# Expert stage: all low weight parts on VectorE, its other work dealt over eight units

**Trace summary.** The page is one execution under the profiler, slowest core; times in us unless marked ns, Lnnn a source line. Parts: engine busy times, 40 slices in busy tenths (PEclk is TensorE's granted clock), DMA queues, the critical chain, the costliest instruction groups (busy, mean ns, idle before and its releaser), DMA issues.

```text
span 1004.6 us, 15992 instructions
## 1 busy us (share of the span) xinstructions
PE 909.0 (90%) x5950; PEld 828.4 (82%) x5950; DVE 579.3 (58%) x977; ACT 500.9 (50%) x879; POOL 272.8 (27%) x152
## 2 busy tenths in 40 slices
PE   0379999999999999999999999995499999999995
PEld 0368677788888888889999999994499999999995
DVE  2578433342223233323479888886388778788882
ACT  2352422232233223223455555541498888888882
POOL 1364030010001001001334555553313333333333
PEclk9996999999999999999999999997699999999998
DMA  7122977030004102001554555521788888888862
GB/s 217 65 75 87 253 238 201 1 105 0 0 1 144 55 0 62 23 0 46 163 165 137 182 169 170 178 69 43 233 246 232 228 235 237 235 235 241 230 181 32
DMA packets 56045, 135.96 MB, mean 135 GB/s; under 512 B 9491, under 2 KB 26515, under 8 KB 55988
## 3 DMA queue, kind: packets, MB, share of 16 engines
q1 hardware_dynamic: 42242, 105.69, 34.5%
q0 software_dynamic: 12800, 28.50, 11.9%
q10 hardware_dynamic: 946, 1.03, 0.4%
HBM read 105.40 MB, written 29.79 MB: 135 GB/s over the span
## 4 chain that ended last, share of the span: by engine, by line
PE 77%; DVE 13%; DMA 3%; ACT 2%; issue 2%; POOL 1%; SPq 1%; POOLq 0%; ACTq 0%; DVEq 0%
PE bank L1010 24%; PE bank L1012 23%; PE bank L1011 23%; DVE big L738 2%; DVE w_lo L547 2%; DVE h_lo L553 2%; DVE mix L738 2%; DMA cvec<-in_cond_v 2%; PE bank L1075 1%; PE bank L1329 1%; DVE w_lo L564 1%; DMA routed_x<-rows,small 1%; PE bank L1065 1%; ACT w_hi L348 1%; PE bank L1249 1%
## 5 line engine op out<-in xcount | busy, mean ns | idle before, releaser
L553 DVE SCALAR_TENSOR_TENSOR h_lo<-bank,h_hi 128x512 fp32r<-128x512 f32 x192 | 131.9, 689 | 253.9 <-ACT h_hi L353 253.6
L353 ACT ACTIVATE h_hi<-bank 128x512 fp32r<-128x512 f32 x192 | 114.3, 597 | 328.1 <-PE bank L1012 266.9
L1010 PE MATMUL bank<-act_hi,w_hi 128*128 (+2 forms) x528 | 181.2, 343 | 38.1 <-DVE w_lo L564 37.9
L939 POOL TENSOR_TENSOR w_lo<-raw,w_hi 128x1024 fp32r<-128x1024 f32 x42 | 104.5, 2498 | 406.9 <-ACT w_hi L348 406.8
L1010 PE MATMUL bank<-h_hi,w_hi 128*128 128x256 f32 (+1 forms) x528 | 184.9, 350 | 6.1 <-DVE h_lo L569 3.6
L348 ACT ACTIVATE w_hi<-raw 128x1024 fp32r<-128x1024 f32 x172 | 183.6, 1070 | 0.0
L547 DVE TENSOR_TENSOR w_lo<-raw,w_hi 128x1024 fp32r<-128x1024 f32 x130 | 159.9, 1231 | 37.1 <-ACT w_hi L348 35.6
L1012 PE MATMUL bank<-act_hi,w_lo 128*128 (+2 forms) x528 | 178.5, 338 | 0.0
L1011 PE MATMUL bank<-act_lo,w_hi 128*128 (+2 forms) x528 | 178.4, 338 | 0.0
L1011 PE MATMUL bank<-h_lo,w_hi 128*128 128x256 f32 (+1 forms) x528 | 177.7, 337 | 0.0
L1012 PE MATMUL bank<-h_hi,w_lo 128*128 128x256 f32 (+1 forms) x528 | 177.6, 336 | 0.0
(11 more groups left out here) (175 smaller groups left out, 1487.7 us busy)
## 6 DMA issues: line engine op xcount, KB each, us to landing
raw<-in_w_moe SPq DMA_DIRECT2D x92, 512.0 KB, 4.7
raw<-in_w_ex SPq DMA_DIRECT2D x64, 512.0 KB, 3.9
routed_x<-pad_rows POOLq DMA_DIRECT2D x2, 8385.0 KB, 39.9
raw<-in_w_sh SPq DMA_DIRECT2D x12, 512.0 KB, 4.5
big<-routed_x SPq DMA_DIRECT2D x22, 258.0 KB, 4.3
big<-in_moe_b SPq DMA_DIRECT2D x23, 128.0 KB, 4.7
big<-in_xT SPq DMA_DIRECT2D x4, 512.0 KB, 14.4
raw<-in_w_l SPq DMA_DIRECT2D x4, 512.0 KB, 15.5
```

The costliest lines, as they stand in the source:

```text
L353: act.activation(h_hi[:, u % RING, :], bank[u % RING][:, :], ACT.Relu).then_inc(hi, 1)
L553: dve.scalar_tensor_tensor(h_lo[:, u % RING, :], bank[u % RING][:, :], 0.0, h_hi[:, u % RING, :].bitcast(F32), ALU.max, ALU.subtract).then ...
L939: pool.tensor_tensor(w_lo[:, slot, c], raw[:, q, :], w_hi[:, slot, c].bitcast(F32), ALU.subtract)\
L1010: pe.matmul(out, a_hi, b_hi, start=start, stop=False, skip_group_check=True)
```

**Timings so far.**

| what | before |
|---|---|
| median of 3 runs | 1005.58 us (1004.99 to 1006.73) |
| profiled execution | 1006.27 us, its span 1004.6 us |
| PE busy | 909.0 us, 90% of the span |
| DVE busy | 579.3 us, 58% |
| ACT busy | 500.9 us, 50% |
| POOL busy | 272.8 us, 27% |
| mean granted clock of TensorE | 0.963 |
| 600 to 620 us: busy of PE, DVE, ACT, POOL | 19.11, 18.73, 9.47, 10.95 us of 20 |
| w_lo on POOL, L939 | x42, median 2.41 us |
| w_lo on DVE, L547 | x130, mean 1.23 us |

**Task.**

```python
def _L1_cond_ref(hidden_states, type_idx, expert_wi, expert_wo, share_wi, share_wo, gate_vecs, gate_w1, gate_w2):
    ...
    out_a = jnp.einsum('bsf,bfd->bsd', jax.nn.relu(jnp.einsum('bsd,bdf->bsf', hidden_states, expert_wi[idx_a])), expert_wo[idx_a])
    out_b = jnp.einsum('bsf,bfd->bsd', jax.nn.relu(jnp.einsum('bsd,bdf->bsf', hidden_states, expert_wi[idx_b])), expert_wo[idx_b])
    ...
    expert_out = out_a * wa + out_b * wb
    gi = jnp.concatenate([expert_out[:, 0], s0[:, 0], s1[:, 0], s2[:, 0]], axis=-1)
    g = jax.nn.softmax(jax.nn.relu(gi @ gate_w1) @ gate_w2, axis=-1)
    out = expert_out * g[:, 0, None, None] + s0 * g[:, 1, None, None] + s1 * g[:, 2, None, None] + s2 * g[:, 3, None, None]
    return out

def _L1_ffn_ref(x, Wr, W1, b1, W2, b2):
    ...
    logits = jnp.einsum('bsh,eh->bse', x, Wr)
    probs = jax.nn.softmax(logits, axis=-1)
    top_v, top_i = jax.lax.top_k(probs, K)
    top_v = top_v / jnp.sum(top_v, axis=-1, keepdims=True)
    ...
```

**Patch.** In the expert stage VectorE makes all four w_lo quarters, one in each unit, and GpSimd only sends rows (it still makes quarters 2 and 3 of the first expert's weights and of the other stages). VectorE's work in the units of a step:

| unit | before | after |
|---|---|---|
| 0 | w_lo | w_lo, mix part 2 (batch s-2) |
| 1 | experts_sum, w_lo | experts_sum, w_lo |
| 2 | take_logits, likeliest with pick | w_lo |
| 3 | gate_hidden | w_lo, gate_hidden, take_logits, likeliest |
| 4 | w_lo, gate_logits | w_lo, gate_logits, pick |
| 5 | gate_softmax, w_lo | gate_softmax, w_lo, row_weights |
| 6 | mix parts 0, 1, 2 | w_lo, mix part 0 |
| 7 | slots with row weights | w_lo, mix part 1, slots |

On TensorE mix_rows goes from unit 1 to behind gate_experts in unit 2, and the wait for the taken logits goes from gate_experts to gate_second in unit 4. On ScalarE the exponentials of the tops go from unit 3 to unit 4.

```diff
@@ -475,9 +475,8 @@
                         if not (last and k == 1):
 
                             split_hi(W_EX + 2 * s + k + 1, 1 - k, u)
-                    if U == 3 and routes:
+                    if U == 4 and routes:
                         tops_exps(s - 2)
-                    if U == 4 and routes:
                         rows_out(s - 2, routes)
 
             act.wait_ge(x1_out, 32)
@@ -746,10 +745,10 @@
                 linked(logit_step, 1, b)(dve.tensor_reduce(r_max, lg, AX_X, ALU.max))
                 dve.tensor_tensor(r_l, lg, r_max.unsqueeze(2).to_broadcast([P, SUBS, E8]), ALU.subtract).then_inc(logits_taken, 1)
 
-            def likeliest(b, first):
-
-
-                link = linked(likely_step, 5, b)
+            def likeliest(b):
+
+
+                link = linked(likely_step, 2, b)
                 dve.wait_ge(logits_taken, b + 1)
                 link(dve.tensor_scalar(r_l, r_l, EXP_UNDERFLOW, None, ALU.max))
                 for t in range(SUBS):
@@ -759,6 +758,10 @@
                 for t in range(SUBS):
                     last = dve.max_index(r_idx[:, t, :], tops[:, t, :], r_l[:, t, :])
                 link(last)
+
+            def pick(b, first):
+
+                link = linked(pick_step, 3, b)
                 for k in range(CHOICES):
                     last = dve.tensor_tensor(r_pick[k], con[:, C_IOTA:C_IOTA + E8].unsqueeze(1).to_broadcast([P, SUBS, E8]),
                                              r_idx[:, :, k:k + 1].to_broadcast([P, SUBS, E8]), ALU.is_equal)
@@ -771,9 +774,9 @@
                 dve.tensor_tensor(seen[:, 2 * E8:3 * E8], seen[:, E8:2 * E8], r_both[:, 1, :], ALU.add).then_inc(picked_done, 1)
                 dve.wait_ge(picked_done, b + 1)
 
-            def slots(b, first, at=RANK_PS):
-
-                link = linked(slot_step, 4, b)
+            def row_weights(b, first):
+
+                link = linked(weight_step, 2, b)
                 dve.wait_ge(tops_exp, b + 1)
                 link(dve.tensor_tensor(r_max, tops_e[:, :, 0], tops_e[:, :, 1], ALU.add))
                 link(dve.reciprocal(r_max, r_max))
@@ -782,6 +785,10 @@
                 dve.tensor_copy(rows[:, :, :, D].bitcast(I32),
                                 ic[:, bass.ds(SUBS + b * SUBS, SUBS)].unsqueeze(2).to_broadcast([P, SUBS, CHOICES]))
                 dve.tensor_tensor(rows[:, :, :, D + 1], tops_e, r_max.unsqueeze(2).to_broadcast([P, SUBS, CHOICES]), ALU.mult)
+
+            def slots(b, first, at=RANK_PS):
+
+                link = linked(slot_step, 2, b)
                 dve.wait_ge(count_ready, b + 1)
                 dve.tensor_copy(seen[:, 0:E8], seen[:, SUBS * E8:(SUBS + 1) * E8]).then_inc(seen_done, 1)
                 dve.tensor_tensor(r_l, at.rearrange("p (t e) -> p t e", e=E8),
@@ -805,33 +812,43 @@
                         gate_softmax(s - 1)
                     if U == 1 and gates:
                         experts_sum(s - 1)
-                    if experts and u < 2 and not (last and k == 1):
+                    if experts and not (last and k == 1):
                         split_lo(W_EX + 2 * s + k + 1, 1 - k, u)
-                    if U == 2 and routes:
-                        take_logits(s - 2)
-                        likeliest(s - 2, routes == 1)
                     if U == 3 and gates:
                         gate_hidden(s - 1)
+                    if U == 3 and routes:
+                        take_logits(s - 2)
+                        likeliest(s - 2)
                     if U == 4 and gates:
                         gate_logits(s - 1)
-                    if U == 6 and gates:
-                        for n in range(SHARED):
-                            mix_in(s - 1, n, gates == 1)
+                    if U == 4 and routes:
+                        pick(s - 2, routes == 1)
+                    if U == 5 and routes:
+                        row_weights(s - 2, routes == 1)
+                    if U in (6, 7) and gates:
+                        mix_in(s - 1, U - 6, gates == 1)
                     if U == 7 and routes:
                         slots(s - 2, routes == 1)
+                    if U == 0 and routes:
+                        mix_in(s - 2, SHARED - 1, routes == 1)
 
             def expert_tail():
+                mix_in(BATCHES - 2, SHARED - 1, False)
                 take_logits(BATCHES - 2)
-                likeliest(BATCHES - 2, False)
+                likeliest(BATCHES - 2)
+                pick(BATCHES - 2, False)
                 experts_sum(BATCHES - 1)
                 gate_hidden(BATCHES - 1)
                 gate_logits(BATCHES - 1)
+                row_weights(BATCHES - 2, False)
                 slots(BATCHES - 2, False, RANK6_PS)
                 gate_softmax(BATCHES - 1)
                 for n in range(SHARED):
                     mix_in(BATCHES - 1, n, False)
                 take_logits(BATCHES - 1)
-                likeliest(BATCHES - 1, False)
+                likeliest(BATCHES - 1)
+                pick(BATCHES - 1, False)
+                row_weights(BATCHES - 1, False)
                 slots(BATCHES - 1, False, RANK7_PS)
 
             link(dve.memset(seen, 0.0))
@@ -971,17 +988,9 @@
                         pool.indirect_dma_start(out=routed_x, out_offset=bass.IndirectOffsetOnAxis(
                             ap=slot_i[:, k, t:t + 1].bitcast(U32), axis=0), in_=rows[:, t, k, :], in_offset=None).then_inc(sent, 16)
 
-            for s in range(3):
-                for k in range(2):
-                    split_set(W_EX + 2 * s + k, k)
+            split_set(W_EX, 0)
             pool.wait_ge(pads_in, 16 * SUBS)
-            for s in range(3, BATCHES):
-                split_set(W_EX + 2 * s, 0)
-                pool.wait_ge(rows_done, CHOICES * (s - 2))
-                pool.wait_ge(slots_done, s - 2)
-                send()
-                split_set(W_EX + 2 * s + 1, 1)
-            for b in range(BATCHES - 3, BATCHES):
+            for b in range(BATCHES):
                 pool.wait_ge(rows_done, CHOICES * (b + 1))
                 pool.wait_ge(slots_done, b + 1)
                 send()
@@ -1239,10 +1248,10 @@
                                              src[:, c, 0:TOKENS:SEQ], start=(n == c == 0), stop=(n == SHARED - 1 and c == DC - 1))
                 last.then_inc(gate_shared_ready, 1)
 
-            def gate_experts(b, routed):
-
-                if routed:
-                    pe.wait_ge(logits_taken, b)
+            def gate_experts(b, ranked):
+
+                if ranked:
+                    pe.wait_ge(ranks_taken, b - 1)
                 pe.wait_ge(ex_sum_done, b + 1)
                 for m in range(DC):
                     for c in range(DC):
@@ -1294,11 +1303,13 @@
                         ex_down(s, 0, UNITS - 2 + u, not downs)
                     elif not k and u < 2 and downs:
                         ex_down(s - 1, 1, UNITS - 2 + u, downs == 1)
-                    if U == 1 and routes:
-                        mix_rows(s - 2, routes == 1)
                     if U == 2 and gates:
-                        gate_experts(s - 1, routes)
+                        gate_experts(s - 1, routes == 2)
+                        if routes:
+                            mix_rows(s - 2, routes == 1)
                     if U == 4 and gates:
+                        if routes:
+                            pe.wait_ge(logits_taken, s - 1)
                         gate_second(s - 1)
                     if U == 6 and routes:
                         pe.wait_ge(gate_logits_done, s)
@@ -1315,7 +1326,8 @@
             mix_rows(BATCHES - 2, False)
             ex_down(BATCHES - 1, 1, UNITS - 1, False)
             ranks(BATCHES - 2, False, RANK6_PS)
-            gate_experts(BATCHES - 1, True)
+            pe.wait_ge(logits_taken, BATCHES - 1)
+            gate_experts(BATCHES - 1, False)
             gate_second(BATCHES - 1)
             mix_rows(BATCHES - 1, False)
             ranks(BATCHES - 1, True, RANK7_PS)
```

More of the change, by code:

```diff
@@ L195, in program @@
         experts_gated, mix_done, mix_step = sem("experts_gated"), sem("mix_done"), sem("mix_step")
-        hidden_step, max_step, softmax_step, logit_step, likely_step, slot_step, seen_done = (sem(n) for n in (
-            "hidden_step", "max_step", "softmax_step", "logit_step", "likely_step", "slot_step", "seen_done"))
+        hidden_step, max_step, softmax_step, logit_step, likely_step, pick_step, slot_step, weight_step, seen_done = (sem(n) for n in (
+            "hidden_step", "max_step", "softmax_step", "logit_step", "likely_step", "pick_step", "slot_step", "weight_step", "seen_done"))
         logits_ready, logits_taken, mix_rows_ready, rows_done = sem("logits_ready"), sem("logits_taken"), sem("mix_rows_ready"), sem("rows_done")
```

**After the run.** Change in run time: -1.0%.

The changed kernel takes 996.36 us (median of 4 runs, 994.37 to 997.99), the kernel before 1005.29 us in the same comparison (1004.34 to 1006.73). The ratio is 0.9896, with a 95% interval of 0.9877 to 0.9915, so by the ratio 10.5 us are gone; the two medians lie 8.9 us apart.

The account below looks back on a forecast made before the run. TensorE's path was taken to bound the expert stage, with VectorE causing the missing 1.3 us per batch. Six batches give 7.8 us, plus about 0.7, less 0.8 (tail) and 0.7 (stalls): 7.0 us, so 998.6 us, range 995.5 to 1002.5.

Parts of the forecast that it names:

- GpSimd's tensor work holds VectorE up, and without it VectorE's load falls and the missing time comes back: Expert stage, VectorE: w_lo adds 4.9 us per batch, ended hold-ups remove 8.0; load falls from some 24.5 to 21.4 us.
- The gate matmul's wait for the logits is up to 0.8 us per batch: Expert stage, TensorE: the gate matmul no longer waits for the older batch's logits, a wait of up to 0.8 us per batch.
- TensorE's floor is some 26.2 us a batch, 1.3 us are missing, and 0.7 us of stalls stay in the stage: Expert stage: products 23.0 us plus small matmuls about 3.2, against 27.52 measured; 1.3 us won per batch, about 0.7 staying.
- 0.8 us are lost in the tail: Tail: the last part of a mix stands after the slots and TensorE waits for it, costing 0.8 us.
- The rival: units 3 to 7 are overfull and w_lo comes late, 1010 us: VectorE's units hold up to 3.6 us against TensorE's 3.3; w_lo 0.7 us late in 16 steps; slower given 0.05.

**Why the prediction was right or wrong.**

The direction was right and the size too small: forecast 998.6 us, 0.7% less than 1005.58, with a range down to 995.5; measured 996.36 us by the median, and by the ratio to the kernel before 0.9896 (0.9877 to 0.9915), 1.04% less, which on 1005.58 is 995.1 us. The median lies inside the range, the time by the ratio just below it. That VectorE is what TensorE waited for was right. Two steps failed. In the sum, the expert stage was given 7.8 us (1.3 us in each of six batches, 0.7 in another, less 0.7 for stalls that stay), and it gave 10.4 us with no stall left. In the mechanism, the gain was to come from a VectorE that GpSimd no longer holds up and that so carries less, and a kernel in which that alone was changed got slower.

**The main cause.** A batch is here the time from its gate matmul to that of the next batch, the mean of five. TensorE lost 1.7 us in each routed batch of the kernel before, because VectorE ran late and TensorE waited for it at three places: 1.04 us at the gate matmul, which waited for the older batch's logits, 0.31 us at the second gate matmul, 0.35 us at a product that needed h_lo. After the change it loses nothing: the batch fell from 27.62 to 25.87 us and TensorE is busy 27.00 of 27 us. Two things together did it: the gate matmul no longer waits for the logits, and VectorE's stretches between two h_lo are short. The first alone gave nothing. The second alone gave at best 1.1 of the 1.75 us, and that only with the logits taken ahead of a w_lo quarter; behind it, it cost time. In a table, each a kernel that was run; where the wait was moved, the row matmuls moved behind the gate matmul and the taking of the logits to unit 3 with it:

| VectorE's stretches | gate matmul waits for the logits | wait moved |
|---|---|---|
| as before | batch 27.62, 1005.3 us | 27.86, ratio 1.001 |
| only mix cut up, GpSimd makes w_lo | not run | 26.94, ratio 0.9996 |
| w_lo off GpSimd, mix in one piece, logits taken behind a w_lo | 28.28, ratio 1.0062 | not run |
| w_lo off GpSimd, mix in one piece, logits taken first | 26.50, ratio 0.9928 | not run |
| w_lo off GpSimd, mix in one piece, wait moved | not run | 25.87, ratio 0.9895 |
| all spread, GpSimd makes w_lo | not run | 25.87, ratio 0.9913 |
| the change: both | not run | 25.87, ratio 0.9896 |

In the kernels whose batch is 25.87 us, the longest run of VectorE work from the start of one h_lo to the next is 3.9 us with the change, 4.2 us with all spread and w_lo on GpSimd, 4.8 us with w_lo on VectorE and mix in one piece. In those that stall although the wait was moved it is 6.9 us (the mix block, two of its three operations held at 2.8 us) or 5.8 us (a mix part, row weights and slots; there the gate matmul waited up to 0.4 us for the sum of the expert outputs, which VectorE reached late). With w_lo off GpSimd and mix in one piece it is 4.1 us, and TensorE's only late start in a batch is the gate matmul's for the logits, 2.14 us behind its neighbour or, with the logits taken first, 0.65. So moving w_lo to VectorE and spreading VectorE's work are two ways to one end, and the change does both.

**GpSimd's tensor work holds VectorE up, and without it VectorE's load falls and the missing time comes back.** The first half is right: mix fell from 2.8 to 0.75 us, VectorE's load from 24.3 to 22.4 us in 27 although it got four more w_lo quarters per batch (some 21.5 us per batch of 25.87, where 21.4 was forecast). The second half is where the mechanism failed. With w_lo alone moved to VectorE the kernel took 1012.15 us, ratio 1.0062, slower than before. With the new order and GpSimd still at w_lo, mix at 2.5 us on average, it took 997.24 us, ratio 0.9913. The Trainium skill ("SBUF — State Buffer", section "Who interferes with whom") says that a VectorE instruction with two inputs in SBUF contends with a GpSimd instruction that reads SBUF, and that the second to come waits out the whole instruction. The traces agree: a 128x2 operation of the row weights was recorded from 621.26 us, behind the start of GpSimd's w_lo at 620.74, took 2.36 us and ended within 0.02 us of it; in the kernel before a pick operation of 128x16 elements took 2.91 us and ended within 0.04 us of a w_lo. The record of that pick operation begins 0.46 us ahead of GpSimd's, so the start in a record does not show which came first.

**The gate matmul's wait for the logits is up to 0.8 us per batch.** It cost 1.04 us, and moving it brings nothing by itself. With that wait moved (and the row matmuls and the taking of the logits with it), w_lo and mix as before, the kernel took 1007.34 us, ratio 1.001: a product behind the mix block now started 0.94 us behind its neighbour, the second gate matmul 0.43. And where the wait stayed, its price was set by what stands ahead of the awaited operation: take_logits behind a w_lo quarter gave a batch of 28.28 us, ahead of it 26.50.

**TensorE's floor is some 26.2 us a batch, 1.3 us are missing, and 0.7 us of stalls stay in the stage.** Wrong in size, the step that made the forecast short. The batch missed 1.75 us over a floor of 25.87, and nothing of stalls stayed in it. The small matmuls of a batch take 25.87 - 23.04 = 2.83 us and not 3.2. The spacings that the forecast added up were those of a kernel with gaps: the eight gate matmuls and the step to the next start take 0.91 us behind a gap and 0.80 without one, and some 0.1 us behind each of three gaps is most of the difference. 1.75 us by five intervals is 8.8 us. The first interval and the stretch from the last gate matmul of the stage to the last h_hi gave 1.45 us together (26.35 and 15.09 us before, 24.16 and 15.83 after), and 0.2 us lie ahead of the first gate matmul. That makes the 10.4 us seen at the stage's end.

**0.8 us are lost in the tail.** Measured 1.0 us between the stage's last h_hi and the routed layer's first matmul. 0.6 of it lies ahead of the last mix, where mix_rows now waits for a mix part behind the slots; 0.4 lies behind the last send, in the profile of one execution each.

**The rival: units 3 to 7 are overfull and w_lo comes late, 1010 us.** Nothing of it in the changed kernel, in which TensorE waits for no w_lo: VectorE still waited 11.5 us for h_hi and 4.9 us for w_hi between 536 and 654 us.

**What to carry to other kernels.**

When two engines go round a loop, the row that names the longest wait shows where lateness comes out, not where it arises; before pricing its removal, follow the chain of waits on the other engine back and see what the next wait would be. What counts on the helping engine is the longest stretch between two operations that the bottleneck needs, and what stands ahead of an awaited operation, not its busy share: here 23 us of 27 cost nothing when cut up, and 21 us of 27 left TensorE 2.1 us per batch short in the wrong order (27.98 us in a batch at full clock, 25.87 without a wait). Compare starts of matmuls, not the idle column: with records of 0.28 us at a spacing of 0.12, gaps up to 0.16 us are not in it.

**What the runs showed of the hardware.**

Between steps 2 and 7 the granted clock fell in some batches with a gap just ahead of small matmuls, and in none with the same small matmuls and no gap. With the waits moved and only mix spread, a gate matmul came after 0.39 us of idle, followed by the row and transposing matmuls; some 2 us later the granted clock fell to 0.50, the lower of the two levels (1.2 GHz), for 3 to 4 us (0.71, 0.50 and 0.94 in three stretches of 2 us), and the products started 0.21 us apart and not 0.12. That batch took 27.77 us beside 26.5 us of its neighbours. It fell behind two of that run's four gate matmuls with a gap of 0.43 to 0.70 us between starts. With the wait moved and nothing spread it fell behind one, with a gap of 0.39 us. The changed kernel has the same 20 small matmuls in a row (gate, rows, transposes) with no gap ahead, and its clock stayed at 1.00 from 514 to 651 us. The kernel before kept 1.00 in that stretch too; there the rows and the gate stand apart, though the gate matmul has a gap of 1.02 to 1.16 us in each batch. With w_lo on VectorE and nothing else, where the gate matmul waited 1.9 us and the rows stand apart too, the clock fell behind it in one of five batches. So most gaps brought no fall. Nor is a gap ahead needed: near the start of the stage the clock fell in the kernel before (0.59 and 0.56 at 490 to 494 us) and in the changed one alike (0.54 and 0.60), behind a row of 24 small matmuls of the shared experts' gate that began without a gap and had 0.27 us of idle behind it. The Trainium skill ("TensorE: Matmul & The Clock Gate", section "Part 1: The HAM clock gate") says that the clock follows how busy the array has been lately, with half rate and full rate as its levels. The traces show these two levels, and that the falls come behind rows of small matmuls, with a short idle ahead or behind, fits the rest. That the timed executions of the kernel with the waits moved and only mix spread, 1005.37 us by the median against 1000.57 us for the profiled one, had more such drops is likely from their mean granted clock (0.955 to 0.959, against 0.960), but no trace of them shows it.

Left open: whether GpSimd tensor work added to the changed kernel would cost anything. It was not measured, as no tile for the operations' output fits into SBUF beside the kernel's. So it stays open how much of the changed kernel's gain is owed to the end of the hold-ups and how much to the spreading; each was enough without the other. The moved wait was never measured apart from the row matmuls' new place and the later unit of the logits, nor spreading with the wait left in place. How long a stretch between two h_lo may be is bounded by these runs only, between 4.8 and 5.8 us, and it depends on the place: with the waits moved and only mix spread, 5.1 us in unit 3 passed without a late start.
